# Ternary weight codes transposed in 2-byte words and stored by four chunks, natural feature order, and six tail buffers

### What is the reference?

```
x: [8, 2048, 1024] f32, one [2048, 1024] for each core
xn = layernorm(x)
q, k, v = split(xn @ w_in + b_in)                      # 16 heads of 64
attn    = softmax(q k^T / 8 + alibi, causal) v @ w_out + b_out
act_quant(x):    scale = 127 / max(max|row|, 1e-5); round(x*scale) / scale
weight_quant(w): scale = 1 / max(mean|w|, 1e-5); clip(round(w*scale), -1, 1) / scale
bitlinear(x, w) = act_quant(x) @ weight_quant(w).T
ffn = bitlinear(silu(bitlinear(xn, w_gate)) * bitlinear(xn, w_up), w_down)
y   = x + attn + ffn                    # w_gate, w_up [4096, 1024], w_down [1024, 4096]
```

### What was edited?

Four things change together.

- The fp8 codes are transposed as 2-byte words (two codes in a word) instead of 4-byte words. A chunk takes rows m, m+4, m+8, ... of a stretch of 512 rows, and the transpose writes every fourth group position of a buffer of 2048 words, so that four chunks fill it. One store of 4 KB a partition follows four chunks; there are two such buffers instead of four of 1 KB.
- The loads of the transposed codes then read runs of 128 two-byte words (256 B) instead of 32 four-byte words (128 B), and have the same number of issues.
- The activations keep their feature order: one `tensor_scalar` in place of two interleaved halves. They are still transposed in 4-byte words.
- n2T has six buffers from tile 6 on: four more lie in the region of the gate codes. Loads of tiles 6 to 8 are issued at tile 5, and from then on three tiles ahead.

The one `tensor_scalar` stands in `dve_quant` and, alike, in the first stage. The moving operand of the gate, up and down matmuls steps 2 bytes from code to code instead of 4. ScalarE's sums of absolute values write over their input instead of a junk tile, which makes the space.

```diff
+def n2T_at(s):
+    return s % 2 if s < 6 else (s - 4) % 6
...
-        self.wsrc = [self.w_gate.rearrange("(t p) f -> t p f", p=128),
+        self.wsrc = [self.w_gate.rearrange("(t p m) f -> t m p f", p=128, m=4),
...
-        self.wqm = [b(WS + 512 * i, 512) for i in range(4)]
+        self.wqm = [b(WS + 2048 * i, 2048) for i in range(2)]
...
-        self.n2T = [b(OU + 4096 * i, 4096) for i in range(2)]
+        self.n2T = [b(OU + 4096 * i, 4096) for i in range(2)] + [b(X + 4096 * i, 4096) for i in range(4)]
...
@@ sync
-                self.sp_codes(e, min(64, self.stored + 2))
+                self.sp_codes(e, min(64, self.stored + 4))
...
-                mdv = self.s_md.rearrange("(s g i) (c q k) -> s q i c g k", s=4, i=32, q=4, k=32)
+                mdv = self.s_md.rearrange("(s g i) (c q r) -> s q i c g r", s=4, i=32, q=4, r=128)
...
-                if s >= 2:
-                    e.wait_ge(self.pe["pe_down"], 2 * (s - 1))
...
+                if s < 6:
+                    self.sp_n2T(e, s)
...
+                if s == 5:
+                    for ahead in (6, 7, 8):
+                        self.sp_n2T(e, ahead)
+                elif s > 5 and s + 3 < NT:
+                    self.sp_n2T(e, s + 3)
...
@@ sp_codes
-        for done in range(self.stored, upto):
-            w, c = divmod(done, 32)
-            e.wait_ge(self.dve["dve_code"], done + 1)
-            e.dma_start(out=self.wdst[w][c],
-                        in_=self.wqm[done % 4].bitcast(I32)).then_inc(self.d["d_code%d" % (done % 4)], 16)
-        self.stored = max(self.stored, upto)
+        for g in range(self.stored // 4, upto // 4):
+            w, c = divmod(g, 8)
+            e.wait_ge(self.dve["dve_code"], 4 * g + 4)
+            e.dma_start(out=self.wdst[w][c], in_=self.wqm[g % 2]).then_inc(self.d["d_code%d" % (g % 2)], 16)
+        self.stored = max(self.stored, upto // 4 * 4)
...
+    def sp_n2T(self, e, s):
+        at = n2T_at(s)
+        e.wait_ge(self.d["d_n2s0"], 16 * (s + 1))
+        e.wait_ge(self.d["d_n2s1"], 16 * (s + 1))
+        if 2 <= s < 6:
+            e.wait_ge(self.pe["pe_down"], 2 * (s - 1))
+        elif 6 <= s < 10:
+            e.wait_ge(self.pe["pe_gate"], 8 * NT)
+        elif s >= 10:
+            e.wait_ge(self.pe["pe_down"], 2 * (s - 5))
...
...
@@ sp_wT
-        e.dma_start(out=codes.bitcast(I32)[32 * q:32 * q + 32, :].rearrange("i (c g k) -> i c g k", c=2, k=32),
-                    in_=stored.rearrange("(g i) (c q k) -> q i c g k", i=32, q=4, k=32)[q]).then_inc(self.d[sem], 16)
+        e.dma_start(out=codes[32 * q:32 * q + 32, :].rearrange("i (c g r) -> i c g r", c=4, r=128),
+                    in_=stored.rearrange("(g i) (c q r) -> q i c g r", i=32, q=4, r=128)[q]).then_inc(self.d[sem], 16)
...
@@ tensor
-        mg = self.mg.bitcast(F8).rearrange("p (c t o) -> p c o t", c=2, o=4)
-        nT = [tile.rearrange("p (c h t l) -> p c h l t", c=2, h=2, l=2) for tile in self.nT]
+        mg = self.mg.bitcast(F8).rearrange("p (c t o) -> p c o t", c=4, o=2)
+        nT = [tile.rearrange("p (c t o) -> p c o t", c=4, o=2) for tile in self.nT]
...
@@ act_abs
-        e.activation(out=self.junk, in_=self.wqb[n % NB], func=AF.Abs,
+        e.activation(out=self.wqb[n % NB], in_=self.wqb[n % NB], func=AF.Abs,
...
@@ dve_quant
-            for h in range(2):
-                own.inc(e.tensor_scalar(out=self.nq2.rearrange("t (c h p l) -> t h c p l", c=4, h=2, l=2)[:, h],
-                                        in0=hs[:, 2048 * hf:2048 * hf + 2048].rearrange("t (c p h l) -> t h c p l", c=4, h=2, l=2)[:, h],
-                                        scalar1=MAGIC, scalar2=None, op0=ALU.subtract))
+            own.inc(e.tensor_scalar(out=self.nq2, in0=hs[:, 2048 * hf:2048 * hf + 2048], scalar1=MAGIC, scalar2=None,
+                                    op0=ALU.subtract))
...
@@ dve_code
-        if done >= 4:
-            e.wait_ge(self.d["d_code%d" % (done % 4)], 16 * (done // 4))
-        e.transpose(out=self.wqm[done % 4].bitcast(I32), in_=self.cq.bitcast(I32)).then_inc(self.dve["dve_code"], 1)
+        g, m = divmod(done, 4)
+        if g >= 2:
+            e.wait_ge(self.d["d_code%d" % (g % 2)], 16 * (g // 2))
+        e.transpose(out=self.wqm[g % 2].rearrange("p (j k m) -> p m j k", k=32, m=4)[:, m],
+                    in_=self.cq.rearrange("p (j k) -> p j k", k=32)).then_inc(self.dve["dve_code"], 1)
```

More of the change, by code:

```diff
@@ L281, in __init__ @@
         self.s_acc = d("s_acc", [L, D], F32).ap()
-        self.s_mg = d("s_mg", [INNER, D // 4], I32).ap()
-        self.s_mu = d("s_mu", [INNER, D // 4], I32).ap()
-        self.s_md = d("s_md", [INNER, D // 4], I32).ap()
+        self.s_mg = d("s_mg", [INNER // 4, D * 2], BF16).ap()
+        self.s_mu = d("s_mu", [INNER // 4, D * 2], BF16).ap()
+        self.s_md = d("s_md", [INNER // 4, D * 2], BF16).ap()
         self.s_n2 = d("s_n2", [L, INNER // 2], I32).ap()
@@ L290, in __init__ @@
         self.c_id = nc.inline_tensor(id_np, name="c_id")
-        self.wsrc = [self.w_gate.rearrange("(t p) f -> t p f", p=128),
-                     self.w_up.rearrange("(t p) f -> t p f", p=128),
-                     self.w_down.rearrange("(t p) (s f) -> s t p f", p=128, s=4)]
+        self.wsrc = [self.w_gate.rearrange("(t p m) f -> t m p f", p=128, m=4),
+                     self.w_up.rearrange("(t p m) f -> t m p f", p=128, m=4),
+                     self.w_down.rearrange("(t p m) (s f) -> s t m p f", p=128, m=4, s=4)]
         self.wdst = [w.rearrange("(t p) f -> t p f", p=128) for w in (self.s_mg, self.s_mu, self.s_md)]
@@ L332, in memory @@
         self.ones_row = b(o + 384, 128, 1)
-        self.bv_row = b(o + 512, 1024, 1)
-        self.bo_row = b(o + 1536, 1024, 1)
-        A = (o + 2560 + 15) // 16 * 16
+        self.bo_row = b(o + 512, 1024, 1)
+        A = (o + 1536 + 15) // 16 * 16
         X = A + 16384
@@ L347, in memory @@
         self.wqb = [f(WB + 2048 * i, 1024) for i in range(NB)]
-        self.wqm = [b(WS + 512 * i, 512) for i in range(4)]
-        self.junk = b(WS + 2048, 1024)
-        self.cq = b(WS + 3072, 512)
+        self.wqm = [b(WS + 2048 * i, 2048) for i in range(2)]
+        self.cq = b(WS + 4096, 512)
+        self.bv_row = b(WS, 1024, 1)
         self.wv = b(A, 8192)
@@ L391, in signals @@
         self.d = sems("d_const d_bqk d_bias d_wv d_wo d_wqk0 d_wqk1 d_x0 d_x1 d_x2 d_x3 d_id d_n0 d_n1 "
-                      "d_w0 d_w1 d_w2 d_w3 d_w4 d_w5 d_code0 d_code1 d_code2 d_code3 d_sums0 d_sums1 d_rec d_rbc d_mgT d_muT d_mdT "
-                      "d_acc0 d_acc1 d_acc2 d_acc3 d_nT0 d_nT1 d_nT2 d_nT3 d_n2s0 d_n2s1 d_n2T0 d_n2T1 "
+                      "d_w0 d_w1 d_w2 d_w3 d_w4 d_w5 d_code0 d_code1 d_sums0 d_sums1 d_rec d_rbc d_mgT d_muT d_mdT "
+                      "d_acc0 d_acc1 d_acc2 d_acc3 d_nT0 d_nT1 d_nT2 d_nT3 d_n2s0 d_n2s1 d_n2T0 d_n2T1 d_n2T2 d_n2T3 d_n2T4 d_n2T5 "
                       "d_res0 d_res1 d_y0 d_y1")
@@ L469, in sync @@
                 self.sp_codes_stored(e, 64 + 8 * (k + 1))
-                mdv = self.s_md.rearrange("(s g i) (c q k) -> s q i c g k", s=4, i=32, q=4, k=32)
+                mdv = self.s_md.rearrange("(s g i) (c q r) -> s q i c g r", s=4, i=32, q=4, r=128)
                 for q in range(4):
-                    e.dma_start(out=self.md.bitcast(I32)[32 * q:32 * q + 32, 2048 * k:2048 * k + 2048].rearrange("i (c g k) -> i c g k", c=2, k=32),
+                    e.dma_start(out=self.md[32 * q:32 * q + 32, 4096 * k:4096 * k + 4096].rearrange("i (c g r) -> i c g r", c=4, r=128),
                                 in_=mdv[k, q]).then_inc(self.d["d_mdT"], 16)
@@ L476, in sync @@
                 par = s % 2
-                e.wait_ge(self.d["d_n2s0"], 16 * (s + 1))
-                e.wait_ge(self.d["d_n2s1"], 16 * (s + 1))
-                if s >= 2:
-                    e.wait_ge(self.pe["pe_down"], 2 * (s - 1))
[L481 to L484, removed]
+                if s < 6:
+                    self.sp_n2T(e, s)
                 if s < 2:
@@ L502, in sp_loads @@
             _, w, c = CHUNKS[n]
-            src = self.wsrc[w][c] if w < 2 else self.wsrc[w][c // 8, c % 8]
+            src = self.wsrc[w][c // 4, c % 4] if w < 2 else self.wsrc[w][c // 8, c % 8 // 4, c % 4]
             e.dma_start(out=self.wqb[n % NB], in_=src).then_inc(self.d["d_w%d" % (n % NB)], 16)
@@ L507, in sp_codes @@
     def sp_codes(self, e, upto):
-        for done in range(self.stored, upto):
-            w, c = divmod(done, 32)
-            e.wait_ge(self.dve["dve_code"], done + 1)
-            e.dma_start(out=self.wdst[w][c],
-                        in_=self.wqm[done % 4].bitcast(I32)).then_inc(self.d["d_code%d" % (done % 4)], 16)
-        self.stored = max(self.stored, upto)
+        for g in range(self.stored // 4, upto // 4):
[3 more added lines that the diff above has]
+        self.stored = max(self.stored, upto // 4 * 4)
     def sp_codes_stored(self, e, n):
         self.sp_codes(e, n)
-        for i in range(4):
```

(37 more changed lines are left out.)

### What did one profiled run look like?

How to read it: one execution, slowest core, us unless ns; L and a number is a source line. 1 busy time by engine, 2 the same in 40 slices (tenths; PEclk the granted TensorE clock), 3 DMA queues, 4 the chain that set the end, 5 groups by cost and what they waited for, 6 DMA issues and landing times.

```text
span 1380.4 us, 19536 instructions; the slowest of 8 cores (1361.2 to 1380.4 us)
## 1 busy us (share of the span) xinstructions
PE 1210.6 (88%) x5265; PEld 485.4 (35%) x5304; DVE 793.8 (58%) x1423; ACT 529.6 (38%) x957; POOL 120.5 (9%) x171
## 2 busy tenths in 40 slices
PE   2879787777878887799999999999998999999996
PEld 1333232222322222233444344444443444344342
DVE  6884443675676888321266588888874534511121
ACT  3665798658676666611455211122110011000000
POOL 3211010121111011000000000000000000000000
PEclk9999898989988987799999999999999999999998
DMA  9467895867786678979666437476449134487783
GB/s 184 118 171 159 214 231 148 230 174 200 222 210 216 187 198 187 137 158 207 250 190 188 141 119 174 133 178 120 133 96 196 45 91 107 107 183 170 168 196 77
DMA packets 349001, 228.22 MB, mean 165 GB/s; under 512 B 290144, under 2 KB 304864, under 8 KB 348896
## 3 DMA queue, kind: packets, MB, share of 16 engines
q1 hardware_dynamic: 315696, 176.35, 52.1%
q0 software_dynamic: 30896, 42.23, 13.7%
q10 hardware_dynamic: 2304, 8.39, 1.8%
HBM read 184.72 MB, written 50.46 MB: 170 GB/s over the span
## 4 chain that ended last, share of the span: by engine, by line
PE 62%; DVE 13%; DMA 9%; issue 8%; ACT 5%; SPq 2%; DVEq 1%; POOL 0%; ACTq 0%; POOLq 0%
PE pb L605 30%; PE pb L623 15%; PE pb L681 5%; DMA ar<-s_rec 4%; PE pb L584 4%; ACT ar L805 3%; PE pb L713 3%; PE pb L697 3%; DMA s_rec<-ar 2%; DVE ar L1030 2%; DVE ar L1032 1%; DMA ar<-s_n 1%; PE pb L552 1%; SPq L483 1%; DVE ar L912 1%
## 5 line engine op out<-in xcount | busy, mean ns | idle before, releaser
L605 PE MATMUL pb<-ar 128*128 128x512 fp8e4 x2048 | 462.9, 387 | 0.9 <-DVE ar L876 0.9
L805 ACT ACTIVATE ar<-pb,ar 128x512 bf16<-128x512 f32 (+3 forms) x522 | 264.5, 606 | 128.7 <-PE pb L697 127.9
L605 PEld LDWEIGHTS pb<-ar 128*128 128x128 bf16 x2048 | 196.4, 96 | 265.9 <-issue 1.6
L623 PE MATMUL pb<-ar 128*128 128x512 fp8e4 x1024 | 233.5, 388 | 12.5 <-DMA ar<-s_n 9.6
L780 ACT ACTIVATE ar<-pb,ar 128x512 f32<-128x512 f32 x128 | 88.0, 688 | 377.4 <-PE pb L605 375.5
L681 PE MATMUL pb<-ar 128*128 128x512 bf16 x487 | 140.0, 415 | 45.0 <-DVE ar L1057 20.1
L954 DVE SCALAR_TENSOR_TENSOR ar<-pb,ar 128x512 f32<-128x512 f32 x128 | 94.2, 741 | 129.9 <-PE pb L605 129.2
L713 PE MATMUL pb<-ar 128*65 128x512 bf16 (+3 forms) x502 | 145.1, 374 | 26.0 <-DVE ar L1048 19.1
L623 PEld LDWEIGHTS pb<-ar 128*128 128x128 bf16 x1024 | 98.3, 96 | 147.2 <-issue 17.8
L697 PE MATMUL pb<-ar 64*128 64x512 bf16 (+3 forms) x502 | 118.4, 371 | 21.4 <-ACT ar L805 16.7
L792 ACT ACTIVATE ar<-ar 128x1024 bf16<-128x1024 f32 x96 | 103.2, 1075 | 1.9 <-DMA ar<-w_down 1.9
(11 more groups left out here) (85 smaller groups left out, 765.8 us busy)
## 6 DMA issues: line engine op xcount, KB each, us to landing
ar<-w_gate SPq DMA_DIRECT2D x64, 512.0 KB, 5.4
ar<-w_up SPq DMA_DIRECT2D x64, 512.0 KB, 5.2
ar<-w_down SPq DMA_DIRECT2D x64, 512.0 KB, 5.9
ar<-x SPq DMA_DIRECT2D x32, 512.0 KB, 5.1
s_n<-ar POOLq DMA_DIRECT2D x32, 512.0 KB, 6.0
ar<-s_n SPq DMA_DIRECT2D x64, 256.0 KB, 7.5
ar<-s_rec POOLq DMA_DIRECT2D x32, 256.0 KB, 6.9
s_acc<-ar ACTq DMA_DIRECT2D x16, 512.0 KB, 7.6
```

Of the source, the lines that this page charges most:

```text
L605: ins = e.matmul(self.P[g % 6][:], nT[t % 4][:, c // 4, c % 4 // 2, c % 2], codes[:, c // 4, c % 4, 512 * oc:512 * oc + 512], start=(c == ...
L623: ins = e.matmul(self.P[6 + half][:], n2T[s % 2][:, c // 4, c % 4 // 2, c % 2], md[:, c // 4, c % 4, 512 * half:512 * half + 512], start=( ...
L805: ins = e.activation(out=self.p_sb[loc][at["ring"]][:, q0 - 512 * j:q1 - 512 * j], in_=self.P[at["bank"]][0:128, q0 - st["wlo"]:q1 - st["w ...
```

### How fast was the old version?

| | before |
|---|---|
| time, median of 3 | 1378.48 us (1378.34 to 1379.33) |
| the profiled execution | 1381.99 us, span 1380.4 us on the slowest core (1361.2 to 1380.4 over the cores) |
| PE busy | 1210.6 us, 88% |
| DVE busy | 793.8 us, 58% |
| ACT busy | 529.6 us, 38% |
| chain that ended last | PE 62%, DVE 13%, DMA 9%, issue 8%, ACT 5%, SPq 2% |
| DMA packets | 349001, of them under 512 B 290144 |
| 400 to 550 us | PE 116.44, DVE 118.81, ACT 95.78 us busy |
| 900 to 980 us | PE 80.00, DVE 70.42 us busy |
| 1240 to 1380 us | PE 125.27, DVE 24.27 us busy |

### Faster or slower?

Run time went up by 3.0%.

The changed kernel takes 1420.46 us (median) against 1378.9 us for the kernel before in the same comparison, a ratio of 1.030 with a 95% interval of 1.026 to 1.035: about 42 us slower. The profiled execution took 1420.14 us, its span on the slowest core is 1418.6 us.

A forecast was written before the change was run, and what follows sets the result against it. The prediction took TensorE to bound the feed forward stage and VectorE to carry much of the attention chain. Its sum was 1378.5 - 9 + 4.5 - 3 - 1 = 1370 us, with a range of 1359 to 1383.

The forecast's parts named there:

- The price of the transpose: Code transpose on VectorE: time goes by elements, about 1.04 ns each, so 0.71 us a chunk, 0.27 us more.
- strongest way to the other side: Strided 2-byte transpose takes about 1 us, VectorE exceeds 28.8 us a tile, attention grows 12 us or more: about 1385 us.
- Its share on the chain: Attention stage: about a quarter of the 17 us added to VectorE by 64 code transposes counts, a loss of 4.5 us.
- the bad case: Slow strided transpose of about 1 us: VectorE over 28.8 us a tile in tiles 4 to 11, about 1385 us in all.
- the matmuls keep their pace: Matmuls on TensorE: their pace was taken as unchanged, so no gain or loss was counted.
- Removing waits for the activations of the down product (n2T): Feed forward stage: TensorE's 9.6 us of n2T waits and slow matmuls behind; 11.5 us at most, 9 us counted.
- the wait before the first down tile: Feed forward stage: TensorE's 6.9 us n2T wait, read as a SyncE queue, goes away with its slow matmuls' 1.9 us.
- six buffers: Feed forward stage: six n2T buffers take away most of the other 2.7 us of n2T waits.
- Two links of the forecast: Before the first down tile: VectorE no longer stands 7.0 us for a store; code loads with doubled runs issue faster.
- The 3 us from half the packets of the gate codes: Attention stage: half as many gate code packets crowd the small transfer behind the mask less, 3 us back.
- the 1 us from the merged subtraction: First stage: the merged subtraction gives 1 us back.
- The small transfer behind the mask: Attention stage: a transfer TensorE awaited for 8.0 us, taken to be crowded by gate code packets; 3 us back.

### Why was the prediction wrong?

The forecast was 1370 us, a gain of 8; the kernel takes 1420. The main cause is the code transpose, which takes 1319 ns instead of 445: with it put back to 4-byte words alone, the kernel takes 1369 us, 0.9935 of the time before, so the transpose is worth 51 us against a net loss of 42. The whole account, in shares of the time before: transpose +0.037, issue order of the tail +0.010, step of the moving operand -0.016, sum +0.031; measured +0.030. The first two shares are good to about 0.006 each, and the transpose's is its cost with the faster matmuls in place.

Point by point:

- The price of the transpose was the step that failed. The prediction took the time to go by elements, 0.27 us more for a chunk (0.71 us in all), and left the output's step out of the sum. The first half was right: written contiguously, the 2-byte transpose took 711 ns. Writing every fourth word took it to 1319 ns. The prediction named this as its strongest way to the other side, but at about 1 us and 1385 us; both the transpose and what it does were larger. The Trainium skill, "Vector Engine (DVE) Microarchitecture Reference", section 3.8, has the transpose array sustain one element per cycle per lane. The contiguous runs agree in that each further element took the same time, 1.04 ns (445, 712 and 1245 ns for 256, 512 and 1024 elements of 4 bytes), and 512 elements of 2 bytes took 711 ns. The strided one, 1319 ns for 512, does not agree.
- Its share on the chain was mis-sized. A quarter of the extra VectorE time was taken to count in attention. Between the changed kernel and the one with 4-byte transposes the first gate matmul moved from 694.61 to 661.69 us, 33 us, for 64 chunks x 0.874 = 56 us of VectorE: about 0.6. At the forecast price of 0.71 us it was 0.6 too (9.9 of 17 us, in one run). No row stood behind the quarter. Added work on an engine whose list others wait for extended waits that were already there: three of TensorE's went from 44.8 to 75.9 us, and back to 46.4 with 4-byte transposes. The granted clock late in the stage was 0.83 before, 0.77 in the changed kernel and 0.81 with the transposes put back; how much of the 33 us came through the clock was not separated.
- A VectorE bound in tiles 4 to 11, where it makes the w_down codes, was named only for the bad case, as more than 28.8 us of its work in a tile. It came though VectorE was busy for only 27.95 us: its chain with the gaps in it took 30.1 us a tile, where the matmuls alone take 27.6, about 20 us over eight tiles. With 4-byte transposes these tiles ran without a break.
- That the matmuls keep their pace was wrong, to the good. A step of 2 bytes instead of 4 between the fp8 codes of the moving operand takes a matmul of 512 columns from 225 to 216 ns. With that step alone in the kernel before, the time fell by 22 us (0.9839, 0.9798 to 0.9880). It hid as much of the loss.
- Removing waits for the activations of the down product (n2T) was forecast to gain 9 us: up to 8.8 from the wait before the first down tile and the slow matmuls behind it, up to 2.7 from six buffers. The buffers lost 13 us instead: with the old tail alone put back (two buffers, nothing loaded ahead) the changed kernel took 1405.9 us. The step that failed here was to count buffers and not the queue. Twelve n2T loads are issued between the residual loads of tiles 5 and 6. VectorE stood 20.2 us for those of tile 6, and TensorE 9.8 us for the PSUM bank. With six buffers filled only one tile ahead, and so without the burst, the kernel took 1406.2 us, so the burst is the cause and not the buffers.
- The wait before the first down tile stayed, at 6.0 of 6.9 us, and the 64 matmuls behind it still took 16.37 us (16.31 before). Two links of the forecast were there: VectorE no longer stood 7.0 us for a store, and the last w_down loads were issued in 3.5 us instead of 7.8. But the chain still went from the last code chunk, transposed by 1057.5 us, over its store, the w_down loads and the n2T loads to the first down matmul at 1081.3 us: 24 us, against 26 before, and the slow transposes had made that last chunk late. With 4-byte transposes this wait was 3.3 us, with these and the old tail at most 1.5; with 2-byte transposes written contiguously it was 7.9 us. So what sets it is only in part shown.
- The 3 us from half the packets of the gate codes and the 1 us from the merged subtraction weren't seen. With transposes and tail put back the kernel took 0.9867 (0.9843 to 0.9892), not less than the 0.9839 of the matmul step alone. The small transfer behind the mask still took 10.33 us in the changed kernel and 11.00 us with transposes and tail put back, against 11.79 before, and TensorE's wait behind it was 10.7 and 8.6 us, against 8.0 before.

A right price for the transpose would have saved the number only by luck. With 2-byte transposes written contiguously (711 ns, as forecast) the kernel took 1383 us in one run, the upper end of the range, and it was that low because the 22 us that the matmuls gave, which the prediction had put at nothing, about cancel the 22 us by which the tail was misjudged (13 lost instead of 9 gained).

### What carries over to other kernels?

An operation whose output pattern changes is a new operation: its price is measured with the step, not scaled from the row of the contiguous one. A VectorE instruction between others that are waited for can count with more than its engine's share of the chain: here about 0.6 of the added time did. The layout that made a store and its loads larger was not worth its transpose (packets fell by 17% for no gain that was seen), while the same layout's smaller step for the moving operand was worth 22 us. A prefetch in a queue that issues in order has to stand behind the loads that are needed sooner.

### What did the runs show of the hardware?

A 32x32 block transpose of VectorE took the same for 512 elements of 2 and of 4 bytes (711 and 712 ns), and 1319 ns when its 2-byte output went to every fourth word, 8 bytes apart. The matmul of 512 fp8 columns took 225 ns at a step of 4 bytes and 216 ns at 2, both at a granted clock of 1.00. The Trainium skill, "SBUF — State Buffer", section "Door 1: The DMA port swizzle", explains the cost of steps by lines of 16 bytes and has at least two accesses to a line go at full bandwidth. Both steps here make two or more (2 writes of the transpose, 4 reads of the matmul), and both cost time, so for these two operations the measurement goes against the free range given there. Whether the transpose's cost begins at a step of 4 bytes, and at which step the matmul is free, wasn't tried.

Four loads of w_down codes, 256 KB each, took SyncE 5.6 to 7.8 us to issue in the kernel before, with runs of 128 B, and 3.4 to 3.8 us in the changed kernel, with runs of 256 B.
